# Tile 0's bias rows by a product on chip, another order in up(0), and the last tile's tail on three queues

## The edit

- Tile 0's rows: VectorE multiplies the transposed attention by bias_k for tile 0's four samples, a TensorE product with ones (8 x 128) sums this over k into ps_turn, and ScalarE copies it to `rows`. Only the rows of tiles 1 to 3 are still read back in the first broadcast. The second half of W_base is issued ahead of the wait for agg_b, and tile 1's x ahead of that broadcast.
- up(0): all high-by-high products of both halves come first, then for each half high by low and low by high.
- The last tile: its eight xq moves are issued 3 on SyncE's queue, 3 on ScalarE's and 2 on GpSimd's; c_hi is made half by half from two PSUM banks; base runs the gate's columns first, then the two halves, into ps_mix and ps_up; the update is added one half after the other; and the output is stored in two halves on two queues. In step NT the convolution's first products come ahead of the turn of hw.

The new semaphores and the three places where a bank's name is only replaced are left out.

```diff
         rows = sb("rows", [P, B * C])
+        ones8, att_bias = sb("ones8", [KATT, P]), sb("att_bias", [KATT, SPT, C])
...
-        def turned(gp):
-            return ps_ct[:, 0, gp * HALF:(gp + 1) * HALF].rearrange("m (b k o) -> m b k o", b=SPT, k=KC)
+        def turn_bank(t, gp):
+            return ps_conv if final(t) and gp == 1 else ps_ct
+        def turned(t, gp):
+            return turn_bank(t, gp)[:, 0, gp * HALF:(gp + 1) * HALF].rearrange("m (b k o) -> m b k o", b=SPT, k=KC)
...
+        def final(t):
+            return isinstance(t, int) and t == NT - 1
+        def base_banks(t):
+            return ps_up if final(t) else ps_base
+        def gate_columns(t):
+            return ps_mix[:, 0, 0:P + E1] if final(t) else ps_base[:, 0, HALF:L1W]
         def columns_of(x):
...
+        def wait_xq(eng, t, gp):
+            if final(t) and gp == 1:
+                eng.wait_ge(xq_in[gp], NT * XQ - 16 * SPT // 2)
+                eng.wait_ge(xq_last, 16 * SPT // 2)
+            else:
+                eng.wait_ge(xq_in[gp], (t + 1) * XQ)
         def move_x(eng, gp, b):
...
             load_base(0)
+            load_base(1)
...
             sp.wait_ge(rows_out, 16)
-            sp.dma_start(rows[:, 0:EARLY], rows_dram[0:EARLY].partition_broadcast(P)).then_inc(rows_in[0], 16)
-            load_base(1)
             load_x(1, 1)
+            sp.dma_start(rows[:, P:EARLY], rows_dram[P:EARLY].partition_broadcast(P)).then_inc(rows_in[0], 16)
             sp.dma_start(g1_raw[:], w_gate).then_inc(in_gate, 16)
...
                     for gp in range(GP):
-                        for b in range(SPT // 2 + gp):
+                        for b in range(SPT // 2 - gp if final(i) else SPT // 2 + gp):
                             move_x(sp, gp, b)
...
-                    sp.wait_ge(out_done, (i - 1) * 2)
-                    sp.dma_start(out_rows[bass.ds((i - 2) * P, P), :], ot[:, par]).then_inc(stored[par], 16)
+                    if final(i - 2):
+                        sp.wait_ge(out_done, NT * 2 - 1)
+                        sp.dma_start(out_rows[(NT - 1) * P:NT * P, 0:HALF], ot[:, par, 0:HALF]).then_inc(stored[par], 16)
+                    else:
+                        sp.wait_ge(out_done, (i - 1) * 2)
+                        sp.dma_start(out_rows[bass.ds((i - 2) * P, P), :], ot[:, par]).then_inc(stored[par], 16)
...
             for par in range(2):
-                sp.wait_ge(stored[par], 16 * (NT // 2))
+                sp.wait_ge(stored[par], 16 * (NT // 2) + 16 * par)
...
                         pool.wait_ge(xqhi_done, 2 * i - 1 + gp)
-                        pool.wait_ge(xq_in[gp], i * XQ)
+                        wait_xq(pool, i - 1, gp)
                         pool.tensor_tensor(xq_lo[:, gp], xq[:, gp], xq_hi[:, gp], ALU.subtract)\
...
                     order_x(i + 1, 1 - par)
+                if final(i):
+                    pool.wait_ge(x1_done, 2 * NT)
+                    for b in range(SPT // 2, SPT):
+                        pool.dma_start(xq[:, 1, b], x1s[b * C + CG:(b + 1) * C]).then_inc(xq_last, 16)
                 if once(i + 1) and once(i - 1):
...
-                act.wait_ge(xq_in[gp], i * XQ)
+                wait_xq(act, i - 1, gp)
                 after(act, conv_done, 2 * i - 3 + gp)
...
             clear_mix(1)
+            act.wait_ge(row0_done, 1)
+            act.activation(rows[:, 0:P], ps_turn[:, 0, 0:P], ACT.Copy).then_inc(row0_ready, 1)
             for n in range(LB_FILL):
...
-                    act.wait_ge(ct_done, i * 2)
+                    if not final(i - 1):
+                        act.wait_ge(ct_done, i * 2)
                     for gp in range(GP):
-                        act.activation(chunk_major(c_hi, gp), turned(gp), ACT.Copy).then_inc(chi_done, 1)
+                        if final(i - 1):
+                            act.wait_ge(ct_done, i * 2 - 1 + gp)
+                        act.activation(chunk_major(c_hi, gp), turned(i - 1, gp), ACT.Copy).then_inc(chi_done, 1)
                 if once(i):
...
                     for gp in range(GP):
-                        for b in range(SPT // 2 + gp, SPT):
+                        for b in range(1, SPT // 2) if final(i) and gp == 1 else range(SPT // 2 + gp, SPT):
                             move_x(act, gp, b)
...
             iterate(act, body)
+            act.wait_ge(out_done, NT * 2)
+            act.dma_start(out_rows[(NT - 1) * P:NT * P, HALF:H], ot[:, (NT - 1) % 2, HALF:H])\
+                .then_inc(stored[(NT - 1) % 2], 16)
...
             dve.memset(taps[:], 0.0).then_inc(taps_zero, 1)
+            dve.memset(ones8[:], 1.0).then_inc(ones_ready, 1)
...
+                if isinstance(t, int) and t == 0:
+                    dve.wait_ge(row0_ready, 1)
+                if isinstance(t, int) and t == 1:
+                    dve.wait_ge(rows_in[0], 16)
                 if isinstance(t, int) and t == EARLY // P:
...
+            dve.wait_ge(in_bias, 16)
+            dve.wait_ge(attT_copied, 1)
+            dve.tensor_tensor(att_bias[:], attT[:, 0:SPT].unsqueeze(2).to_broadcast([KATT, SPT, C]),
+                              biask_s[:].unsqueeze(1).to_broadcast([KATT, SPT, C]), ALU.mult).then_inc(attbias_ready, 1)
             dve.wait_ge(aggb_done, 1)
...
                 low_part(n)
-            dve.wait_ge(rows_in[0], 16)
             y_sum(0)
...
                     dve.wait_ge(c32b_done, t + 1)
-                dve.transpose(ps_ct[:, 0, gp * HALF:(gp + 1) * HALF], c32[:, gp]).then_inc(ct_done, 1)
+                dve.transpose(turn_bank(t, gp)[:, 0, gp * HALF:(gp + 1) * HALF], c32[:, gp]).then_inc(ct_done, 1)
...
                     after(dve, stored[par], pair_count(i, par, -4))
-                dve.tensor_tensor(ot[:, par, j * HALF:(j + 1) * HALF], ps_base[:, j, 0:HALF],
+                if final(i - 2) and j == 1:
+                    dve.wait_ge(delta_done, NT + 1)
+                dve.tensor_tensor(ot[:, par, j * HALF:(j + 1) * HALF], base_banks(i - 2)[:, j, 0:HALF],
                                   x1b[:, par, j * HALF:(j + 1) * HALF], ALU.add).then_inc(out_done, 1)
...
             pe.matmul(ps_mix[:, 0, 0:C], attT[:], biask_s[:], start=True, stop=True).then_inc(aggb_done, 1)
+            pe.wait_ge(attbias_ready, 1)
+            pe.wait_ge(ones_ready, 1)
+            pe.matmul(ps_turn[:, 0, 0:P], ones8[:], att_bias[:].rearrange("k b o -> k (b o)"), start=True, stop=True)\
+                .then_inc(row0_done, 1)
             pe.wait_ge(spread_ready, 1)
...
+            def last_base():
+                pe.wait_ge(c32b_done, NT)
+                pe.wait_ge(x1_done, 2 * NT)
+                pe.wait_ge(chi_done, 2 * NT)
+                for into, j, cols, done in ((gate_columns(NT - 1), 0, slice(HALF, L1W), basegate_done),
+                                            (ps_up[:, 0, 0:HALF], 0, slice(0, HALF), None),
+                                            (ps_up[:, 1, 0:HALF], 1, slice(0, HALF), base_done)):
+                    for q in range(NQ):
+                        for w in (base_hi, base_lo):
+                            pe.matmul(into, c_hi[:, q], w[:, q, j, cols], start=(q == 0 and w is base_hi), stop=False,
+                                      skip_group_check=True)
+                    if j == 1:
+                        turn_hw(NT - 1)
+                    pe.wait_ge(clo_done, 2 * NT)
+                    for q in range(NQ):
+                        mm = pe.matmul(into, c_lo[:, q], base_hi[:, q, j, cols], start=False, stop=(q == NQ - 1),
+                                       skip_group_check=True)
+                    if done is not None:
+                        mm.then_inc(done, 1)
+                pe.wait_ge(hthi_done, NT)
+                for j in range(2):
+                    for n, (lhs, w) in enumerate(((hT_hi, b1_hi), (hT_hi, b1_lo), (hT_lo, b1_hi))):
+                        if n == 2 and j == 0:
+                            pe.wait_ge(htlo_done, NT)
+                        mm = pe.matmul(ps_up[:, j, 0:HALF], lhs[:], w[:, j * HALF:(j + 1) * HALF],
+                                       start=False, stop=(n == 2), skip_group_check=True)
+                    mm.then_inc(delta_done, 1)
             def pair_of_x(t, par):
...
             fill(NQ)
+            pe.wait_ge(row0_ready, 1)
             fill(LB_FILL)
...
-            pe.wait_ge(fill_lo, LB_FILL)
+            def first_up():
+                halves = ((1, slice(HALF, L0W), upgate_done), (0, slice(0, HALF), up_done))
+                pe.wait_ge(fill_hi, LB_FILL)
+                pe.wait_ge(fill_lo, 2)
+                for j, cols, _ in halves:
+                    for k in range(KC):
+                        pe.matmul(ps_up[:, j, 0:cols.stop - cols.start], y_hi[:, k], up_hi[:, k, cols], start=(k == 0),
+                                  stop=False, skip_group_check=True)
+                pe.wait_ge(fill_lo, LB_FILL)
+                for j, cols, done in halves:
```

(38 more changed lines are left out.)

## The program it belongs to

```python
def _L0_cond_ref(x, embedding, W0, b0, W1, b1, W2, b2, weight, bias_k):
    h = gelu(embedding @ W0 + b0)
    h = gelu(h @ W1 + b1)
    att = softmax(h @ W2 + b2)                      # (128, 8)
    agg_w = einsum('bk,koi->boi', att, weight[..., 0])
    agg_b = att @ bias_k                            # (128, 32): the bias rows
    return einsum('boi,bih->boh', agg_w, x) + agg_b[:, :, None]
# _L0_ffn_ref:  x @ W_up.T + the rank-8 update of the top-1 of 4 experts
# _L1_cond_ref: grouped convolution, 9 taps over h, + context and side bias
# _L1_ffn_ref:  x @ W_base.T + b_base + the rank-16 updates of the top-2 of 8 experts
x = x + _L0_ffn_ref(_L0_cond_ref(x, cond_128, ...))     # x is (128, 32, 512), float32
x = x + _L1_ffn_ref(_L1_cond_ref(x, cond_128, ...))
```

## Where the time went without the edit

| what | before |
|---|---|
| time, median of 3 runs | 367.9 us (367.82 to 369.98) |
| the profiled execution's own time | 369.63 us |
| its span | 367.8 us |
| busy share of PE, DVE, ACT, POOL | 95%, 65%, 38%, 53% |
| chain that ended last, by engine | PE 86%, DVE 4%, DMA 3%, ACT 2% |

### Its profile

How to read it: one execution, slowest core, us unless ns; L and a number is a source line. 1 busy time by engine, 2 the same in 40 slices (tenths; PEclk the granted TensorE clock), 3 DMA queues, 4 the chain that set the end, 5 groups by cost and what they waited for, 6 DMA issues and landing times.

```text
span 367.8 us, 9143 instructions
## 1 busy us (share of the span) xinstructions
PE 351.1 (95%) x2593; PEld 344.8 (94%) x2593; DVE 238.3 (65%) x981; ACT 139.6 (38%) x414; POOL 196.3 (53%) x228
## 2 busy tenths in 40 slices
PE   3878999999999999999999999999999999999975
PEld 2778799999999999999999999999999999999974
DVE  3557878666667666666666667666666766766653
ACT  5464434333343333433334333343433333334330
POOL 5576546645555556665445545666545555566430
PEclk9969989999999999999999999999999999999999
DMA  7544439444323322344433233333333333332221
GB/s 160 142 157 119 98 117 175 121 89 86 84 59 57 80 77 74 85 86 86 86 69 74 56 80 76 75 85 86 86 86 79 64 56 80 76 74 57 60 58 59
DMA packets 54301, 31.98 MB, mean 87 GB/s; under 512 B 43868, under 2 KB 44300, under 8 KB 54288
## 3 DMA queue, kind: packets, MB, share of 16 engines
q1 hardware_dynamic: 39632, 27.68, 31.0%
q10 hardware_dynamic: 14416, 3.73, 7.1%
q0 software_dynamic: 240, 0.41, 0.5%
HBM read 14.35 MB, written 8.93 MB: 63 GB/s over the span
## 4 chain that ended last, share of the span: by engine, by line
PE 86%; DVE 4%; DMA 3%; ACT 2%; issue 2%; ACTq 1%; POOL 0%; DVEq 0%; POOLq 0%
PE ps_base L1126 19%; PE ps_up L957 18%; PE ps_base L1131 9%; PE ps_up L962 9%; PE ps_mix L1019 7%; PE ps_conv L979 7%; PE ps_mix L979 6%; PE ps_base L1105 6%; PE ps_up L1004 2%; ACTq L294 1%; DMA rows<-agg_rows 1%; PE ps_turn L988 1%; DMA agg_rows<-agg_b 1%; PE ps_turn L996 1%; DMA xq<-x1s 1%
## 5 line engine op out<-in xcount | busy, mean ns | idle before, releaser
L473 POOL TENSOR_TENSOR y_lo<-y,y_hi 128x512 fp32r<-128x512 f32 x30 | 38.7, 1291 | 118.6 <-ACT y_hi L535 118.6
L1126 PE MATMUL ps_base<-base_hi,c_hi 128*128 128x392 f32 (+1 forms) x256 | 78.2, 322 | 2.1 <-ACT c_hi L602 1.6
L957 PE MATMUL ps_up<-up_hi,y_hi 128*128 128x292 f32 (+1 forms) x256 | 72.9, 307 | 3.0 <-DVE up_lo L642 3.0
L1126 PE MATMUL ps_base<-base_lo,c_hi 128*128 128x392 f32 (+1 forms) x256 | 75.4, 311 | 0.0
L957 PE MATMUL ps_up<-up_lo,y_hi 128*128 128x292 f32 (+1 forms) x256 | 70.7, 297 | 0.0
L452 POOL TENSOR_TENSOR xq_lo<-xq,xq_hi 128x260 fp32r<-128x260 f32 x64 | 47.6, 744 | 25.0 <-ACT xq_hi L517 25.0
L461 POOL TENSOR_TENSOR x1b<-x1s,bbase_s 128x256 f32<-128x256 f32 x64 | 56.6, 912 | 0.0
L957 PEld LDWEIGHTS ps_up<-up_hi,y_hi 128*128 128x128 f32 x256 | 49.8, 195 | 4.0 <-DVE up_lo L642 3.2
L1126 PEld LDWEIGHTS ps_base<-base_hi,c_hi 128*128 128x128 f32 x256 | 48.2, 188 | 2.8 <-DVE ot L780 2.2
L957 PEld LDWEIGHTS ps_up<-up_lo,y_hi 128*128 128x128 f32 x256 | 50.0, 195 | 0.0
L1131 PE MATMUL ps_base<-base_hi,c_lo 128*128 128x392 f32 (+1 forms) x256 | 48.5, 311 | 0.0
(11 more groups left out here) (181 smaller groups left out, 658.4 us busy)
## 6 DMA issues: line engine op xcount, KB each, us to landing
xt<-in_x SPq DMA_DIRECT2D x32, 256.0 KB, 2.7
out_x<-ot SPq DMA_DIRECT2D x32, 256.0 KB, 2.0
xq<-x1s SPq DMA_DIRECT2D x160, 32.5 KB, 2.1
xq<-x1s ACTq DMA_DIRECT2D x96, 32.5 KB, 2.2
rows<-agg_rows SPq DMA_DIRECT2D x2, 597.0 KB, 4.3
wbase_raw<-in_L_ffn_W_base SPq DMA_DIRECT2D x2, 512.0 KB, 7.5
rows<-agg_rows SPq DMA_DIRECT2D x1, 598.0 KB, 4.6
wup_raw<-in_L_ffn_W_up ACTq DMA_DIRECT2D x2, 256.0 KB, 6.0
```

Of the source, the lines that this page charges most:

```text
L473: pool.tensor_tensor(y_lo[:], y32[:], y_hi[:], ALU.subtract).then_inc(ylo_done, 1)
L957: pe.matmul(into, y_hi[:, k], w[:, k, cols], start=(k == 0 and w is up_hi), stop=False, skip_group_check=True)
L1126: pe.matmul(ps_base[:, j, 0:width], c_hi[:, q], w[:, q, j, 0:width], start=(q == 0 and w is base_hi), stop=False, skip_group_check=True)
```

## A guess before measuring

The prediction took TensorE to bound the kernel nearly everywhere, but not where the change acts. Its terms, 2.0 + 1.0 + 1.8 = 4.8 us, led from 367.9 to a forecast of 363.1 us, range 361.0 to 365.8.

## On the chip

Change in run time: -1.2%.

The changed kernel took 363.92 us (median, 362.94 to 364.24) and the kernel before, beside it, 368.94 us (367.82 to 370.08): a ratio of 0.9878, 95% interval 0.9843 to 0.9913. Beside the later experiments the changed kernel took 363.57 us and the kernel before 368.49 us, 0.9866 (0.9821 to 0.9910). Of all executions in this document one, at 369.70 us (of the last kernel but one under the experiments), ran in the chip's slower state and is left out of the times and ratios.

A forecast was written before the change was run, and what follows sets the result against it.

The forecast's parts named there:

- The product brings tile 0's sum forward by 2.0 us: Start: bias rows made on chip let tile 0's sum start near 17.1 us, not 19.06 us, gaining 2.0 us.
- the half microsecond that TensorE pays for the added product: Start: making the rows on chip pushes TensorE back by an estimated half microsecond.
- The clock then stays at 1.00: During up(0) of tile 0: the granted clock stays at 1.00 instead of 0.50 for 5.67 us, counted as 1.0 us.
- The reorder of up(0): Start: hi-by-hi first, up(0) no longer waits for the last two low parts; gap shrinks to about 0.4 us.
- The tail gives 1.8 us: End: earlier last xq, gate columns first and the store in halves together count 1.8 us.
- the transfers: End: three queues bring the second half of the last xq about 0.7 us sooner.
- The store in halves: End: storing the output in halves on two queues adds little.
- late rows of tile 1 and slow moves by GpSimd: Strongest way to no gain: these and a falling clock eat 3.8 us and 1 us more, 369 us; no separate chance.
- The sum of 4.8 us: Whole kernel: 2.0 + 1.0 + 1.8 = 4.8 us gained, from 367.9 to 363.1 us.

The follow-up runs named there:

- the last kernel but one under the experiments: Kernel before with the change's tail, the old start and 24 thrown-away products in TensorE's wait for the rows: 365.74 us, ratio 0.9925.

## Review

### Why the prediction came true

The main cause of the 5.0 us (368.94 to 363.92 us; 4.5 us by the ratio of 0.9878) is that tile 0's bias rows no longer go through DRAM: before, VectorE waited 2.80 us for their broadcast and TensorE stood still for 2.95 us; now the rows lie ready at 11.45 us, and TensorE stands for 0.39 us and keeps its clock. In four profiles of kernels with the round trip, tile 0's sum started at 18.80 to 20.48 us (mean 19.31 us), in four with the rows made on chip at 16.70 to 17.41 us (mean 16.95 us): 2.4 us, or 2.0 us without the one late broadcast (20.48 us). The new start with the old tail took 364.64 us beside 368.03 us (ratio 0.9927, 2.7 us), so it carries the larger part; the new tail with the old start took 366.46 us (0.9969, 1.1 us). The new load order, which came with the start, shows no gain of its own: from tile 1's sum to tile 2's it took 12.62 to 12.67 us in four profiles with the old one and 12.61 to 12.64 us in three with the new one (in the fourth, 14.10 us, the clock fell there); from tile 0's to tile 1's at a kept clock it took 9.26 us with the old one and 9.08 to 9.11 us with the new one, so it can be worth 0.2 us there at most.

- *The product brings tile 0's sum forward by 2.0 us.* Right: 1.65 us in the two profiles that were compared, 2.0 to 2.4 us over eight. By times, the kernel in which the wait was left (new tail, old start, TensorE kept busy with thrown-away products) took 365.74 us and the changed kernel beside it 363.57 us: 2.2 us. That the sum would start near 17.1 us held (17.41 us), with the half microsecond that TensorE pays for the added product: its first fill began at 12.08 us in place of 11.53 us.
- *The clock then stays at 1.00, worth 1.0 us because ScalarE's copies stand in the way.* The mechanism of the clock is shown: the kernel before with 24 thrown-away products in the wait had 1.00 in place of 0.50, and tile 1's sum followed tile 0's after 9.26 us, not 10.34 us. That is 1.08 us for this fall. The reason given for the size is not what the profiles show. ScalarE's copy of z (the gated columns from which up's update is made) did stand behind the clearing of mix_all (the turn ended near 23.4 us, the copy began at 24.09 us), but TensorE had other turns to do until 24.69 us and began the product that needs z at 24.73 us, just as z was ready (24.67 us). What gave time back was VectorE: at full clock up(0) took 3.3 us in place of 5.8 us, and TensorE then stood still for VectorE's work on the gate, 0.94 us in the changed kernel and 1.04 us in the kernel before with the wait filled (there the gate itself began only when ebias_s had landed, 1.31 us after VectorE was free):

```profile
23.06 0.31 PE L1054 MATMUL ps_turn<-ident,zm 128*96 128x128 f32 x1 [0.94 <-DVE lb_w L684]
```

  So the size was right in part by luck. The prediction also left out that the clock can fall again. In the profile of before it fell a second time, near 46.7 us, and from tile 2's sum to tile 3's it took 12.92 us; in the seven other profiles, with either start, 11.47 to 11.81 us. The times agree: of 36 executions of the kernel before, the eleven with a mean clock of 0.988 or less had a median of 368.69 us, the twelve with 0.994 or more 367.32 us. What makes the second fall come in some executions and not in others stays open.
- *The reorder of up(0) lets it start without the last two low parts.* This counted for nothing: with the old order in the changed kernel it took 363.07 us, and the distance from tile 0's sum to tile 1's was 9.10 us against 9.11 us. The low parts were done at 18.91 us and y_hi at 18.76 us, so there was almost nothing to skip: TensorE stood for 0.54 us before up(0) with the old order, 0.39 us with the new one.
- *The tail gives 1.8 us.* Too high: 1.26 us in the profiles, from the last x1 sum to the end 16.9 us in place of 18.2 us. Over all eight profiles it was 18.2, 18.2 and 19.4 us with the old tail and four times 16.9 us and once 17.6 us with the new one. The step that was off is the transfers: on three queues they brought the last xq 0.22 us sooner, not 0.7 us (and it came over a microsecond late in the 19.4 us, and 0.6 us late in the 17.6 us). The gate started 1.35 us sooner, not about 2 us. The gated columns hw then waited 0.75 us (356.84 to 357.59 us) for its place behind products of the second half. The store in halves gave about 0.3 us (from the end of the last sum to the end of the span 2.2 us in place of 2.5 us). By times the tail alone gave 1.6 us in medians, 0.9969 (0.9940 to 0.9999) in ratio.
- *On the other side: late rows of tile 1 and slow moves by GpSimd, 369 us.* Neither came: tile 1's sum in the changed kernel follows its product with no wait for rows, and the last xq, two of whose moves GpSimd issued, came 0.22 us sooner.

The sum of 4.8 us was close to 5.0 us partly by luck: the tail was 0.5 us too large, and the second fall of the clock in the kernel before, which the sum did not have, made up for it. The 0.54 us that the two profiles differ by within the loop (294.63 to 294.09 us from tile 3's sum to the last x1 sum) belong to that one execution of the kernel before: in the six other profiles, with either start and either tail, it was 294.06 to 294.26 us.

### What to carry to other kernels

A small value that goes to DRAM only to be broadcast costs its round trip and the scatter of that trip; here a product with ones made tile 0's rows for 0.77 us of TensorE and 0.28 us each of two other engines. Price a standstill of TensorE by what follows it as well: here 2.95 us of waiting were followed by 5.67 us at half the clock, and this cost 1.08 us, not half of the 5.67 us, in part because TensorE at full clock soon waited for VectorE. Before an order is changed to skip a wait, look whether the other input of that step is any earlier; here it was 0.15 us earlier.

### What the runs showed of the hardware that was not expected

- The clock column shows 1.00 from the start, yet the products tell otherwise. From the timeline of the changed kernel, eight turns of the same shape (128 columns), early and later:

```profile
12.08 1.91 PE L971 MATMUL ps_up<-ident,wup_raw 128*128 128x128 f32 x8
...
23.66 1.04 PE L971 MATMUL ps_base<-ident,base_p 128*128 128x128 f32 x8
```

  Both stretches are at 1.00 in the column, and the first ran at about half the pace, as at 1.2 GHz; that it is the clock is inferred from this pace. In the kernel with the new start alone the next eight turns already took 1.30 us, where the changed kernel needed 1.91 us, and its tile 0 sum started at 16.71 us against 17.41 us: the moment at which TensorE speeds up differs between executions. The Trainium skill, "TensorE: Matmul & The Clock Gate", section "What's actually happening", says that the throttled state is the default, that activity releases it, and that the moment varies from run to run. The trace agrees: 1.91 us at first and 1.04 us later, and 1.30 or 1.91 us for the same eight turns. The Trainium skill, "TensorE: Matmul & The Clock Gate", section "Seeing it yourself", warns that the trace events of the clock are not fully to be trusted; the 1.00 beside 1.91 us agrees, though no run here shows whether an event was wrong or missing.
- The round trip of the rows is not of one length: the write took 3.71 us and the broadcast 4.46 us in the profile of before, and 4.02 us and 5.60 us in the profile of the kernel with the new tail and thrown-away products in the wait.
- Beside the experiments the kernel before ran between 366.41 and 371.38 us with a mean clock of 0.986 to 0.999 (36 executions), the changed kernel between 362.89 and 364.52 us with 0.995 to 1.00 (six). The change seems to narrow the scatter as well; how much of that is the round trip and how much the clock was not taken apart.
